# A gated recurrence behind expert layers: z products of the last segment put beside the steps, and tile pairs combined four slots sooner

## The edit

In the last segment the z of the odd blocks (J = 13 and 15) goes to the two banks that the experts' transposed rows used. So the products of blocks 13 to 15 need not wait for the tanh of the block before: those with the rounded z (`z_hi`) are issued with its third step, those with the rest (`z_lo`) with its fourth. The fillers after its second and third step are two instead of four, and four instead of two after its fourth. In all segments the second to fourth pair of tiles is gathered, mixed, transposed and added four slots sooner, and their z is rounded and split four slots sooner.

```diff
--- before.py
+++ after.py
@@ -215,6 +215,11 @@
         BH, BG, BY, BC = 3, 4, 5, 6
         BZ = [7, 0]
 
+        def z_banks(J):
+
+            return BX if J > L // NQ - J_SEG and J % 2 else BZ
+
+
         xv = xT[:, :, :].rearrange("p h (b t) -> p h b t", t=L)
 
 
@@ -429,10 +434,14 @@
                         ev.append(("step", NQ * J + t))
                     if slot == z + 2 * t + 1:
                         ev += [("state", NQ * J + t), ("row", NQ * J + t)]
-                if slot == z - 3:
+                if slot == z - (7 if J % J_SEG else 3):
                     ev.append(("round", J))
-                if slot == z - 1:
-                    ev += [("z_hi", J), ("z_lo", J)]
+
+                by_hi, by_lo = (-4, -2) if J > L // NQ - J_SEG else (-1, -1)
+                if slot == z + by_hi:
+                    ev.append(("z_hi", J))
+                if slot == z + by_lo:
+                    ev.append(("z_lo", J))
             return sorted(ev, key=lambda e: e[0] not in ("step", "state", "row"))
 
         LAST_SLOT = rec_start(L // NQ - 1) + 2 * NQ
@@ -441,8 +450,9 @@
 
             return slot // SLOTS - 1, slot % SLOTS
 
-        PICK_AT = [4 + 8 * (T // 2) + 2 * (T % 2) for T in range(NGS)]
-        MIX_AT = [8 + 8 * (T // 2) + 2 * (T % 2) for T in range(NGS)]
+        PAIR_AT = [0, 4, 12, 20]
+        PICK_AT = [4 + PAIR_AT[T // 2] + 2 * (T % 2) for T in range(NGS)]
+        MIX_AT = [8 + PAIR_AT[T // 2] + 2 * (T % 2) for T in range(NGS)]
 
         def picks_at(slot):
             s, q = seg_slot(slot)
@@ -454,11 +464,11 @@
 
         def turns_at(slot):
             s, q = seg_slot(slot)
-            return [(s, p) for p in range(NGS // 2) if 0 <= s < NSEG and q == 12 + 8 * p]
+            return [(s, p) for p in range(NGS // 2) if 0 <= s < NSEG and q == 12 + PAIR_AT[p]]
 
         def adds_at(slot):
             s, q = seg_slot(slot)
-            return [(s, p) for p in range(NGS // 2) if 0 <= s < NSEG and q == 13 + 8 * p]
+            return [(s, p) for p in range(NGS // 2) if 0 <= s < NSEG and q == 13 + PAIR_AT[p]]
 
         def sends_at(slot):
 
@@ -930,7 +940,7 @@
                 J, t = n // NQ, n % NQ
                 for m in range(DH):
                     wait(act, step_product, DH * n + m + 1)
-                    act.activation(th[:, m, :], PS[:, BZ[m], t * B:(t + 1) * B], ACT.Tanh,
+                    act.activation(th[:, m, :], PS[:, z_banks(J)[m], t * B:(t + 1) * B], ACT.Tanh,
                                    bias=sc[:, 8 + m:9 + m], scale=0.5).then_inc(step_tanh, 1)
 
             def step_state(n):
@@ -1617,12 +1627,18 @@
 
             def z_hi_pe(J):
                 wait(pe, z_rounded, J + 1)
-                wait(pe, step_tanh, DH * NQ * J)
+                if J <= L // NQ - J_SEG:
+                    wait(pe, step_tanh, DH * NQ * J)
+                elif z_banks(J) is BX:
+                    wait(pe, block_rest, UNITS)
+                    wait(pe, step_tanh, DH * NQ * (J - 1))
+                else:
+                    wait(pe, step_tanh, DH * NQ * (J - 1))
                 for m in range(DH):
                     w = slice(m * P, (m + 1) * P)
                     for k in range(DH):
                         z_h = z4h[:, k, :, :].rearrange("p t b -> p (t b)")
-                        o = PS[:, BZ[m], 0:FT]
+                        o = PS[:, z_banks(J)[m], 0:FT]
                         pe.matmul(o, wzh[:, k, w], z_h, start=k == 0, stop=False, skip_group_check=True)
                         pe.matmul(o, wzl[:, k, w], z_h, start=False, stop=False, skip_group_check=True)
 
@@ -1632,7 +1648,7 @@
                     w = slice(m * P, (m + 1) * P)
                     for k in range(DH):
                         z_l = z4l[:, k, :, :].rearrange("p t b -> p (t b)")
-                        last = pe.matmul(PS[:, BZ[m], 0:FT], wzh[:, k, w], z_l,
+                        last = pe.matmul(PS[:, z_banks(J)[m], 0:FT], wzh[:, k, w], z_l,
                                          start=False, stop=False, skip_group_check=True)
                 last.then_inc(z_product, 1)
 
@@ -1641,7 +1657,7 @@
                 for k in range(DH):
                     wait(pe, state_ready, DH * n + k + 1)
                     for m in range(DH):
-                        last = pe.matmul(PS[:, BZ[m], t * B:(t + 1) * B],
+                        last = pe.matmul(PS[:, z_banks(J)[m], t * B:(t + 1) * B],
                                          whT[:, k, m * P:(m + 1) * P], hid[:, k, :], start=False,
                                          stop=t == NQ - 1 and k == DH - 1, skip_group_check=True)
                         if k == DH - 1:
@@ -1693,7 +1709,7 @@
                     if what == "step":
                         step_pe(n)
                         if slot > 4 * UNITS + 3 and n < L - 1:
-                            keep_busy(2 if n % NQ == NQ - 1 else 4)
+                            keep_busy(2 if NQ * (n // NQ) != L - NQ and n % NQ in (1, 2) else 4)
                     if what == "z_hi":
                         z_hi_pe(n)
                     if what == "z_lo":
```

## What the kernel has to compute

```python
# layer 3: eight experts, two chosen per token, plus two shared ones
for e in range(N_EXPERTS):
    h = gelu(x_flat @ r_w1[e].T)
    routed_out = routed_out + h @ r_w2[e].T * gates_full[:, e:e + 1]
x = x + (shared_out + routed_out) / (N_SHARED + TOP_K)
# layer 4: 64 dependent steps over z = x, for all 64 sequences at once
def step(h, z_t):
    gate = sigmoid(h @ Wh.T + z_t @ Wz.T + b)
    h_new = tanh(h * leak + gate * z_t)
    return (h_new, h_new)
x = x + hs
```

## Where the time went without the edit

| | |
|---|---|
| median of 3 runs | 873.21 us (871.63 to 874.55) |
| profiled execution | 872.64 us |
| its span in the profile | 870.8 us |
| TensorE matmul busy | 761.6 us (87%) |
| VectorE busy | 596.2 us (68%) |
| ScalarE busy | 414.2 us (48%) |
| GpSimd busy | 374.2 us (43%) |

### Its profile

The page is one execution under the profiler, slowest core; times in us unless marked ns, Lnnn a source line. Parts: engine busy times, 40 slices in busy tenths (PEclk is TensorE's granted clock), DMA queues, the critical chain, the costliest instruction groups (busy, mean ns, idle before and its releaser), DMA issues. The chain is left out here.

```text
span 870.8 us, 15024 instructions
## 1 busy us (share of the span) xinstructions
PE 761.6 (87%) x5216; PEld 667.3 (77%) x5216; DVE 596.2 (68%) x1093; ACT 414.2 (48%) x835; POOL 374.2 (43%) x397
## 2 busy tenths in 40 slices
PE   6858667899999999999996986986998999899896
PEld 6836346778887878888884865986998898899665
DVE  2467965988888788878889552543875776586374
ACT  2377715456565645555551413332554455355143
POOL 2593332533332333433338073775542442452462
PEclk9998859999999999989997997997999999999999
DMA  9960069000000000000010225894434442542211
GB/s 365 410 251 2 1 236 343 1 1 25 1 25 1 25 0 25 1 25 1 1 38 0 73 84 166 251 294 149 138 100 147 127 140 95 155 122 91 77 58 43
DMA packets 64249, 89.06 MB, mean 102 GB/s; under 512 B 5552, under 2 KB 53552, under 8 KB 64176
## 3 DMA queue, kind: packets, MB, share of 16 engines
q1 hardware_dynamic: 57744, 71.13, 23.7%
q0 software_dynamic: 6144, 16.79, 6.0%
q10 hardware_dynamic: 288, 0.17, 0.1%
HBM read 47.18 MB, written 40.89 MB: 101 GB/s over the span
## 5 line engine op out<-in xcount | busy, mean ns | idle before, releaser
L1350 PE MATMUL PS<-xh,w13h 128*128 128x512 f32 x256 | 105.2, 411 | 6.8 <-DVE xl L1114 5.4
L1351 PE MATMUL PS<-xl,w13h 128*128 128x512 f32 x256 | 103.6, 405 | 0.0
L1352 PE MATMUL PS<-xh,w13l 128*128 128x512 f32 x256 | 102.9, 402 | 0.0
L694 POOL TENSOR_TENSOR cnd<-cnd,gates 128x512 f32<-128x512 f32 x16 | 22.8, 1425 | 176.4 <-ACT cnd L857 176.4
L744 POOL DMA_INDIRECT sorted_x<-ring,slot_of x64 | 63.2, 988 | 55.3 <-DVE slot_of L1195 24.7
L876 ACT ACTIVATE hh<-hbuf 128x512 fp32r<-128x512 f32 x64 | 40.2, 629 | 91.9 <-DVE hbuf L1123 86.3
L1107 DVE TENSOR_TENSOR hlo<-hbuf,hh 128x512 fp32r<-128x512 f32 x64 | 53.9, 842 | 37.5 <-ACT hh L876 37.5
L777 POOL TENSOR_TENSOR o<-z,hid 128x128 f32<-128x128 f32 x64 | 32.0, 500 | 107.1 <-ACT hid L941 107.0
L1226 DVE TENSOR_TENSOR bl<-PS,bh 128x512 fp32r<-128x512 f32 (+1 forms) x48 | 32.1, 668 | 66.4 <-ACT bh L906 66.4
L759 POOL DMA_INDIRECT picked<-sorted_y,slot_by_step x64 | 62.9, 982 | 28.7 <-issue 27.1
L1644 PEld LDWEIGHTS PS<-hid,whT 128*128 128x128 f32 x512 | 62.1, 191 | 16.5 <-ACT hid L941 16.5
(11 more groups left out here) (216 smaller groups left out, 2329.3 us busy)
## 6 DMA issues: line engine op xcount, KB each, us to landing
sorted_x<-zero SPq DMA_DIRECT2D x4, 2944.0 KB, 19.5
rows_in<-sorted_x SPq DMA_DIRECT2D x44, 256.0 KB, 3.5
sorted_y<-by SPq DMA_DIRECT2D x44, 256.0 KB, 2.5
w_raw<-in_wst_dram SPq DMA_DIRECT2D x10, 512.0 KB, 12.9
Xs<-in_xs_dram SPq DMA_DIRECT2D x8, 512.0 KB, 9.8
Tz<-in_tz_dram SPq DMA_DIRECT2D x8, 512.0 KB, 10.8
xT<-in_xt_dram SPq DMA_DIRECT2D x8, 512.0 KB, 12.1
x_rows<-rowbuf SPq DMA_DIRECT2D x16, 256.0 KB, 2.4
```

The lines of the kernel that those rows point to most:

```text
L1350: pe.matmul(o, wh, bh, start=first, stop=False, **kw)
L1351: pe.matmul(o, wh, bl, start=False, stop=False, **kw)
L1352: return pe.matmul(o, wl, bh, start=False, stop=last, **kw)
```

## A guess before measuring

It took the last segment as the bound: after 812 us, sixteen dependent steps in four blocks run behind GpSimd's row gathers. 873.2 + 1.3 + 1.2 + 0.3 - 1.8 = 874.2 us, range 870.8 to 878.

## Timing with the edit

The edit cost 2.2% of the run time.

The kernel after the change takes 891.2 us (median of 4 runs, 887.3 to 897.6), against 873.9 us before (4 runs). The ratio on record is 1.0216, with a 95% interval of 1.0165 to 1.0267 (the two medians alone give 1.020): slower by some 17 us. It was forecast at 874.2 us, with 878 as the upper end.

The account below looks back on a forecast made before the run.

Parts of the forecast that it names:

- 2.5 us lost at the last segment's start: Start of the last segment: first addition to z 1.3 us later, second pair's transposition ahead of the z products 1.2 us more.
- 0.3 us lost in the middle of the kernel: Middle of the kernel, where expert products fill TensorE: 0.3 us lost as VectorE waits on gathers sooner.
- 1.8 us won in the last segment's blocks: Last segment's blocks: 0.5 us gained in the first, 0.2 in the second, 1.1 in the third, whose gathers are past.
- 1.3 us for the first addition: Last segment's start: second pair's first mix precedes the first pair's addition on VectorE, moving it from 820.67 to about 821.95.
- 1.2 us for the transposition: Last segment's start: second pair's transposition precedes the first z products, its rows mixed only around 824.5; 1.2 us lost.
- one of two things at the border: Border of the 11.4 us block: twelve z products on TensorE and a held VectorE gate end late together; only the products clear.
- the 0.7 us that was foreseen: Last segment's blocks: GpSimd's split of z moves to an earlier step and holds VectorE there, some 0.7 us.
- its favourable case: Last segment: mixes ready sooner, start loses only 1 us, three borders fall to a 2.3 us step, 1.1 each: about 870.5.
- the held gate: At the 11.4 us block's border: VectorE's first gate operation held 1.40 us while GpSimd splits z in 1.29 us.
- the 11.4 us block: One of the last segment's two middle blocks, taken as 11.4 and 11.1 us; its border has z products and a held gate.

## Looking back

### Why the prediction was wrong

The main cause is the sooner pairs, in all four segments: with them alone, and the z products and fillers as before, the kernel took 889.4 us against 875.3, 14 us of the loss. Most of the other 3 us are the thinned fillers: with four fillers after every step the last segment took 59.2 us instead of 62.4. No run has the moved products without the sooner pairs.

The forecast was 874.2 us, made of 2.5 us lost at the last segment's start, 0.3 us lost in the middle of the kernel, and 1.8 us won in the last segment's blocks. Measured between the two traces: 4.2 us lost at that start, 10.8 us lost in the three inner segments, and 2.7 us lost in the blocks.

**The middle of the kernel, "I give 0.3 us of loss": this is the step that failed.** The prediction saw the mechanism at the start (the second pair's mix ahead of the first addition, its transposition ahead of the first z products) but priced it in the last segment only, because expert products fill TensorE in the others. They do not fill it there: the engines run their lists in order, and no expert product may pass the transposition that waits. In the inner segments of the trace TensorE idled 1.2 to 1.4 us for the second pair's mix ahead of the first products, and the first gate waited for that pair's addition of 1.06 us. With transposition and addition of the second pair behind the first block's work, the time from a segment's first split of z to its first row fell from 7.6 to 5.5 us (5.0 before), and the kernel took 885.4 us. With the change kept to the last segment the kernel took 882.4 us, and the inner segments had their old 73.0, 73.2 and 70.2 us.

**The blocks beside the experts were not looked at.** A block of four steps took 13.6 us and takes 14.3 while a further pair is prepared. The four gaps between steps do not have the same room: the addition moved from the third gap, where it had cost 0.3 us, to the first, where it costs 0.6, and the transposition to the fourth, which TensorE already fills with products. In the middle segment the first two blocks grew by 0.67 us each and the third not at all (in the two others it grew by 0.2), which makes some 1.3 us; the other 2.6 of its 3.9 lie ahead of its first step, 1.6 of them behind the first split. With only the second pair sooner the kernel took 883.0 us against 873.6, so by the medians that pair carries 9 of the 14 us (7 to 8 by the traces) and the later two the rest. GpSimd's earlier split is not what costs there: with the splits back in their old slots and the pairs sooner, the inner segments took the same time, and only the last one was 1.3 us shorter.

**The last segment's start: right in kind, too small.** Foreseen were 1.3 us for the first addition and 1.2 us for the transposition; measured 1.1 and, with the rest, 3.1. From the addition to the first z product it took 4.5 us, where it had taken 2.5: the mix of the second pair's second tile waited for its gather, and its first operation took 1.38 us instead of 0.35 beside the split of z. The transposition and the z products behind it ran at a granted clock of 0.50 to 0.62, and the products took 2.45 us instead of 1.43. Before the change the clock was 0.50 too (820 to 822 us), after 3.4 us without a matmul, but 1.00 again when the products came; after the change TensorE stood idle a second time, 1.6 us for that mix. Part of this is luck: with only the second pair sooner, transposition and products ran at the full clock and the start took 15.2 us instead of 16.7; why the clock came back sooner there is not shown.

The Trainium skill, page "SBUF — State Buffer", section "Who interferes with whom", says of VectorE and GpSimd that they share one pair of ports: when a VectorE instruction runs in a mode that uses both of its port pairs (tensor_scalar can), the engine that issues first holds the pair for its whole instruction, and the other is blocked. The trace agrees: the split ran from 838.25 to 839.51 us, the mix began at 838.29 and ended at 839.67.

**The blocks of the last segment: the sign was wrong for a reason not considered.** The prediction held that moving the products clears only one of two things at the border, and that the split moves along with its hold on VectorE. The second part is so: with the splits back in their old slots and the products at the borders, the second gap of the last segment's first three blocks was 2.25 us, against 2.9 to 3.0 with the splits early, which is the 0.7 us that was foreseen. But the first wait was not cleared either, it moved: with the clock kept by four fillers the border into the second block fell from 3.74 to 2.76 us, and the gap behind it grew from 2.16 to 2.89, as the next pair's addition stands ahead of that gate and now begins 1.0 us after the step instead of 0.2. First to last step took 39.8 us, and 40.1 with the products left at the borders; before it was 40.3. So the forecast gain of 1.8 us would have been some 0.5 with the clock kept. But two fillers in place of four in steps that wait long let the granted clock fall: 0.86, 0.74 and 0.85 in three blocks, where it had been 1.00. Eight step matmuls took up to 1.97 us instead of 1.10. This made 43.1 us. The prediction counted the fillers as places to fill, and not as what keeps the clock.

The range failed with the middle: nothing in it allowed the cost at the start to come four times. Two slips in the prediction bear on nothing above: its favourable case (1 us lost at the start, 1.1 us won at each of three borders) adds up to 870.9 us and not 870.5, and the held gate that it puts into the 11.4 us block, at 833.59 us, lies in the block before, which took 11.15; the 11.4 us block has its like at 845.01, 1.38 us.

### What to carry to other kernels

When work in a list that all segments share is moved, price it in every segment, and read an inner one as carefully as the last: an engine that is 90% busy is still stopped by an in-order wait. Before moving an addition or a transposition between dependent steps, measure the gap of each step; it should go where the gap has room, and behind the step's own work in the list. Fillers that are taken out must be judged by the granted clock of the windows after it, not by their count.

### What was not expected

Putting one pair back while its neighbours stayed sooner did not restore the time: the kernel took 884.1 us, and two pairs' preparation beside one block made gaps of 4.34 and 4.85 us out of 3.20 and 4.31. The distance between two pairs mattered, not only how early each came.

Where the same work meets the same step gap of an inner segment, the gap mostly repeats to 0.03 us between the traces of different kernels, with a few outliers (3.57 us for 3.33 once before the change), while the whole kernel before ranged over 10 us (868.5 to 879.1). Such gaps settle what the total time cannot.

With two fillers still, but the second pair's transposition and addition behind the first block's work, the clock was 0.85, 1.00 and 1.00 in the three blocks of the last segment that had 0.86, 0.74 and 0.85. How much of the clock's fall is the fillers' and how much the longer waits' was not parted further.
